# A transformer block on one core: its beginning rebuilt, and all its steps put in a new order

## What was changed

- **Loads in two queues.** ScalarE issues wqk in two halves, its bias, the factors and the ones; SP issues x of batch 0, the tables, wv, x of batch 1, wo, the biases, x of batch 2. The wqk split is in two, each waiting for its own half; VectorE's first table product waits for the tables.
- **Factors** are summed by TensorE, 16 fp32 products with the identity into one bank (*sum_factors*); GpSimd's adds are gone. *split_gate* waits for the sum.
- **xn by ScalarE**, four passes per batch with rstd as scale and *centre* (minus mean times rstd, a small VectorE step) as bias. TensorE's transposes wait for each pass. GpSimd keeps only the power; VectorE adds epsilon.
- **Stacks by direct copies.** Every block is copied out of parts, 24 copies of 64 KB per unit, and no copy waits for another. The eight rows of a copy lie four partitions apart. For the first unit SP issues high and middle of q, GpSimd high of k and low of q, ScalarE middle and low of k; all others SP. *stack* is now three steps per unit, one per part.
- **Rotate, rest and low of the second unit of batch 0** move to GpSimd. The ones come by DMA.
- **The first shift is of 4 heads** (*first_shift*), so scores can begin after 11 of the 44 maxima. Warm-up is 10 products, and 5 more (*keep_warm*) stand after turn_x.
- **A new order** of all steps. *store* is a step of its own. On SP: the three stack steps of batch 1's first unit stand ahead of those of batch 0's second unit; x of batch 3 ahead of batch 2's second unit; the second store of batch 0 behind the first copies of batch 3. On TensorE all of project_vg and turn_x of the next batch stand ahead of the first maxima; 16 scores stand ahead of the 23rd maxima; the last 14 maxima of batch 0 and the first ten of batch 1 have no scores between them.

```diff
-WARM_UP = 12
+WARM_UP = 10
+KEEP_WARM = 5
+FIRST_QUEUES = ((SYNC, GPSIMD), (SYNC, SCALAR), (GPSIMD, SCALAR))
+def stack_rows(place):
+    first = 4 * HALF * (place // 4) + place % 4
+    return slice(first, first + 4 * (HALF - 1) + 1, 4)
...
+def shift_heads(kind, b, u):
+    first = u * UH + (UH // 2 if (kind, b, u) == ("shift", 0, 0) else 0)
+    return slice(first, first + (UH // 2 if (b, u) == (0, 0) else UH))
...
         def place(eng, b, u, n, part, placed=None):
...
-            for half in range(2):
-                eng.dma_start(qk[b % PARITIES][n][row + half * HALF:row + (half + 1) * HALF,
-                                                  u * UH:(u + 1) * UH, :],
-                              parts[n * UR:(n + 1) * UR, u, part, half, :]
-                              ).then_inc(signal_of_place, 16)
+            for product, held in enumerate(STACKED_PARTS[n]):
+                if held == part:
+                    for half in range(2):
+                        eng.dma_start(qk[b % PARITIES][n][stack_rows(2 * product + half), u * UH:(u + 1) * UH, :],
+                                      parts[n * UR:(n + 1) * UR, u, part, half, :]
+                                      ).then_inc(placed, 16)
...
+                elif kind == "keep_warm":
+                    for _ in range(KEEP_WARM):
+                        pe.matmul(ring_ps[BANKS - 1][:, :], ident_bf[:], later_k[:], start=True, stop=True)
+                elif kind == "sum_factors":
+                    for k in range(KC):
+                        pe.wait_ge(s_fac[k], 16)
+                        for r in range(RANK):
+                            mm = pe.matmul(ps[:, k * C:(k + 1) * C], ident[:], fac[:, k, r, :],
+                                           start=(k == 0 and r == 0), stop=(k == KC - 1 and r == RANK - 1))
+                    mm.then_inc(done_pe[kind], 1)
                 elif kind == "project_vg":
+                    pe.wait_ge(taken["turn_x"], count("turn_x", b, KC - 1))
                     if b == 0 and i == 0:
-                        pe.wait_ge(s_split, 4)
+                        pe.wait_ge(s_split, count("split", 0, 2))
+                        pe.wait_ge(taken["sum_factors"], 1)
...
-                elif kind in ("rotate", "rest", "low") and b == 0:
+                elif kind in ("rotate", "rest", "low") and (b, i) == (0, 0):
                     rotary_step(dve, kind, b, i)
...
+                elif kind == "normalise":
+                    act.wait_ge(s_rstd, b + 1)
...
+                    for t in range(QT):
+                        act.activation(xn[:, t, :], xbuf[:, b % X_SLOTS, t, :], ACT.Identity,
+                                       bias=centre[:, t:t + 1], scale=rstd[:, t:t + 1]).then_inc(s_xn, 1)
+                elif kind == "split_gate":
+                    act.wait_ge(done_pe["sum_factors"], 1)
+                    act.activation(gate_split[:, 0], summed, ACT.Copy).then_inc(s_gate_high, 1)
...
+                    if i % (UP * EXP_CHUNKS) == (UP * EXP_CHUNKS // 2 if b == 0 and i < UP * EXP_CHUNKS else 0):
                         unit = i // (UP * EXP_CHUNKS)
                         pe.wait_ge(s_shift[b % PARITIES][unit], 16 * SHIFT_ROWS * (b // PARITIES + 1))
```

More of the change, by code:

```diff
@@ L131 @@
[L131 to L149, removed]
@@ L157, in plan @@
+VALUES_AT = (("values", (0, 2)), ("take_o", (0, 2)), ("turn_o", (0, 4)))
 def plan():
     steps = []
[L160 to L178, removed]
+    for b, chain in enumerate(CHAINS):
+        steps += [(time, (kind, b, i)) for kind, i, time in chain]
+        for g in range(GROUPS):
+            chunks = range(g * MAX_CHUNKS, (g + 1) * MAX_CHUNKS)
+            steps += timed([("maxima", b, i) for i in chunks], *MAXIMA[GROUPS * b + g])
+            steps += timed(attention_steps(b, g), *ATTENTION[GROUPS * b + g])
@@ new lines, in place @@
+        def place(eng, b, u, n, part, placed=None):
+            if part == 0:
+                eng.wait_ge(s_high, count("high", b, u))
+            elif part == 1:
+                eng.wait_ge(s_middle, count("middle", b, u))
+            else:
+                wait_rotary(eng, "low", b, u)
+            placed = placed or s_stack[b % PARITIES][u]
+            for product, held in enumerate(STACKED_PARTS[n]):
[4 more added lines that the diff above has]
+                                      ).then_inc(placed, 16)
@@ L368, in _ @@
                 elif kind == "stack":
-                    if b >= PARITIES:
-                        sp.wait_ge(done_pe["scores"], count("scores", b - PARITIES, (i + 1) * UP * EXP_CHUNKS - 1))
-                    stacked = s_stack[b % PARITIES][i]
-                    def repeat(n, part):
-                        sp.wait_ge(s_placed[part], 4 * 16 * (UNITS * b + i + 1))
-                        stack = qk[b % PARITIES][n][:, i * UH:(i + 1) * UH, :]
-                        first, *others = (g * HD for g, held in enumerate(STACKED_PARTS[n]) if held == part)
-                        for row in others:
-                            sp.dma_start(stack[row:row + HD], stack[first:first + HD]).then_inc(stacked, 16)
@@ L394, in _ @@
+                    if b >= PARITIES and part == 0:
+                        sp.wait_ge(done_pe["scores"], count("scores", b - PARITIES, (u + 1) * UP * EXP_CHUNKS - 1))
+                    for n in range(2):
+                        if (b, u) != (0, 0) or FIRST_QUEUES[part][n] == SYNC:
+                            place(sp, b, u, n, part)
+                elif kind == "store":
                     if b == B - 1:
@@ L448, in _ @@
                 elif kind == "project_qk":
[L449 to L450 removed]
+                    if b == 0 and i % 2 == 0:
+                        pe.wait_ge(s_split, count("split", 0, i // 2))
                     pe.wait_ge(taken["turn_x"], count("turn_x", b, KC - 1))
@@ L549, in _ @@
                 elif kind == "project_o":
+                    if b == 0 and i == 0:
+                        pe.wait_ge(s_split, count("split", 0, 3))
                     if b < B - 1:
@@ L945 @@
         "sin": sin,
+        "ones": np.full((SHIFT_ROWS, H * T // 2), TWO_ONES, np.float32),
     }
```

348 lines of the change are left out of this document (186 added, 162 removed).

## What the kernel has to compute

```
xn = layernorm(x)
q, k, v = split(xn @ Wqkv.T + bqkv)           # 16 heads of 16
q, k = rope(q), rope(k)
s = softmax(causal(q @ k.T / 4)) @ v          # per head, then joined
s = s @ Wo.T + bo
g = silu(sum_r(xn @ factors[r]) / sqrt(8) + bias)   # 8 factors, 256 x 256 each
out = x + s * g
```

## Where the time went without the edit

| | |
|---|---|
| time, median of 3 runs | 281.85 us (279.93, 281.85, 281.97) |
| the profiled execution | span 280.9 us from first to last instruction; no total of its own is listed, and the span lies between the runs |
| TensorE, weight load | busy 228.2 us, 142.9 us |
| VectorE, ScalarE, GpSimd | busy 201.8, 139.3, 118.6 us |
| mean granted clock | 0.918 |
| first product of the maxima | 44.78 us |

### Its profile

One profiled execution on the slowest core, in us unless ns is written; L12 is line 12 of the kernel. 1 busy time (PEld: TensorE's weight loads), 2 busy tenths in 40 slices (PEclk: granted clock), 3 DMA queues, 4 the chain that ended last, 5 costly groups with the idle time before them and its releaser, 6 DMA issues.

```text
span 280.9 us, 4735 instructions
## 1 busy us (share of the span) xinstructions
PE 228.2 (81%) x1672; PEld 142.9 (51%) x1672; DVE 201.8 (72%) x623; ACT 139.3 (50%) x259; POOL 118.6 (42%) x85
## 2 busy tenths in 40 slices
PE   6480446878896999999599599997599989999992
PEld 2350333354463665556475375645467546675662
DVE  2879882988977699899657389899145898861125
ACT  1403240022493566598336345678025849748950
POOL 4065780643744413783070156575070890016000
PEclk9986586989999799999999869999599999999998
DMA  6970885830496780267598300067585000002002
GB/s 199 359 245 19 105 101 74 99 55 2 66 100 81 84 124 5 41 81 92 63 105 128 99 0 2 22 93 103 87 103 128 0 3 2 2 1 79 0 2 75
DMA packets 16407, 21.28 MB, mean 76 GB/s; under 512 B 2240, under 2 KB 14912, under 8 KB 15616
## 3 DMA queue, kind: packets, MB, share of 16 engines
q1 hardware_dynamic: 15936, 20.59, 43.6%
q0 software_dynamic: 192, 0.26, 0.7%
q10 hardware_dynamic: 256, 0.13, 0.3%
HBM read 6.16 MB, written 2.10 MB: 29 GB/s over the span
## 4 chain that ended last, share of the span: by engine, by line
PE 36%; DVE 20%; DMA 20%; SPq 13%; ACT 5%; issue 3%; ACTq 2%; DVEq 0%
DMA stack_k<-parts 9%; PE o_ps L416 8%; DVE ring_ps L687 8%; SPq L343 8%; DMA stack_k<-stack_k 7%; PE ring_ps L494 6%; PE ring_ps L470 5%; PE ring_ps L460 5%; SPq L380 4%; PE ring_ps L453 4%; ACT probs L786 3%; DMA xbuf<-x 2%; PE ring_ps L426 2%; PE ring_ps L504 2%; DVE rotated L667 2%
## 5 line engine op out<-in xcount | busy, mean ns | idle before, releaser
L687 DVE CUSTOM_DVE_ANT_0 ring_ps<-ring_ps,later_k 128x512 f32<-128x512 f32 (+3 forms) x224 | 107.1, 541 | 27.3 <-PE ring_ps L470 26.5
L786 ACT ACTIVATE probs<-ring_ps 128x512 f32<-128x512 f32 x160 | 85.6, 613 | 28.6 <-PE ring_ps L504 26.1
L470 PE MATMUL ring_ps<-stack_k,stack_q 96*128 96x512 bf16 (+3 forms) x256 | 64.3, 313 | 18.7 <-DMA stack_k<-stack_k 15.7
L494 PE MATMUL ring_ps<-stack_q,stack_k 98*128 98x512 bf16 (+3 forms) x256 | 60.7, 306 | 4.5 <-DVE rowmax L687 3.8
L470 PEld LDWEIGHTS ring_ps<-stack_k,stack_q 96*128 96x128 bf16 x256 | 22.9, 101 | 39.4 <-issue 22.9
L460 PE MATMUL ring_ps<-wvg_sb,xnT 128*128 128x512 f32 x96 | 32.4, 487 | 11.9 <-DVE wvg_sb L603 11.9
L504 PE MATMUL ring_ps<-ident_bf,later_k 128*128 128x256 bf16 (+1 forms) x160 | 40.8, 255 | 0.0
L416 PE MATMUL o_ps<-probs,vaug 128*17 128x256 f32 (+3 forms) x496 | 36.1, 430 | 0.5 <-ACT probs L786 0.4
L494 PEld LDWEIGHTS ring_ps<-stack_q,stack_k 98*128 98x128 bf16 x256 | 23.1, 99 | 18.3 <-DVE rowmax L687 8.6
L453 PE MATMUL ring_ps<-xnT,wqk_sb 128*128 128x512 f32 x96 | 27.8, 443 | 4.7 <-DVE xnT L612 4.7
L687 DVE DVE_READ_ACCUMULATOR2_ANT rowmax<- 128x1 f32 x224 | 31.3, 140 | 0.0
(11 more groups left out here) (84 smaller groups left out, 303.6 us busy)
## 6 DMA issues: line engine op xcount, KB each, us to landing
stack_q<-stack_q SPq DMA_DIRECT2D x24, 128.0 KB
stack_k<-stack_k SPq DMA_DIRECT2D x24, 128.0 KB
stack_q<-parts SPq DMA_DIRECT2D x46, 64.0 KB
stack_k<-parts SPq DMA_DIRECT2D x46, 64.0 KB
probs<-factors SPq DMA_DIRECT2D x2, 1024.0 KB, 9.7
out<-result SPq DMA_DIRECT2D x8, 256.0 KB, 3.4
xbuf<-x SPq DMA_DIRECT2D x3, 512.0 KB, 8.3
xbuf<-x SPq DMA_DIRECT2D x2, 256.0 KB, 2.9
```

The source lines that it names most:

```text
L470: mm = pe.matmul(ps[:, s * width:(s + 1) * width], qk[b % 2][0][0:DOT_ROWS, h, tile * P:(tile + 1) * P], qk[b % 2][1][0:DOT_ROWS, h, 0:width],
L494: pe.matmul(ps[:, col:col + T - j * P], qk[b % 2][1][0:ROWS, h, j * P:(j + 1) * P], qk[b % 2][0][0:ROWS, h, j * P:T], start=(n == 0), stop ...
L687: last = dve.tensor_tensor_reduce(scores, scores, later_k[:, T - width:], 1.0, LOWEST, ALU.add, ALU.max, rowmax[:, tile, h:h + 1])
L786: act.activation(probs[:, pair % PROB_SLOTS, i % EXP_CHUNKS, :], ps[:, :], ACT.Exp, scale=float(HD) ** -0.5).then_inc(taken[kind], 1)
```

## On the chip

New time over old: 0.9461, so faster.

The changed kernel takes 265.95 us in the median (263.77 to 267.95) against 280.89 for the kernel before on the same chip: a ratio of 0.9461, 95% interval 0.9383 to 0.9539. Run again beside the later experiments it took 264.85, ratio 0.9475 (0.9423 to 0.9526). The prediction was 264, faster. Some executions run a few per cent slower than the others of their kernel: they count in the medians and not in the ratios, of e1 two of four are left and of e8 one, and a profile of such an execution (the first of the changed kernel, e1, e4, e8, e10) serves for rates and waits, and for times only where another run shows the same.

The account below looks back on a forecast made before the run. The prediction took the kernel as bound by TensorE, busy 81% of the span, with holes in it. Span 280.9 less 10.3 in the beginning and 7.7 in later holes gave 262.9, plus 0.95 to the median, 264 us; range 249 to 279.

Parts of the forecast that it names:

- 10.3 in the beginning: Up to batch 1's tenth maximum: work done at 92 us that the kernel before had done at 102.3.
- The last rival: Stack copies not faster: the gain is gone from 0.82 us a copy; 286 us at 75 GB/s, 295 at 66; chance 0.13.
- The start of the projection: First projection of batch 0, after loads, split and xn: to start at 12.0 us, against 12.42 before.
- up to 3 if ScalarE's queue backs up: ScalarE's seven first loads: issue until near 6 us; a backed-up queue would move all up to 3 later.
- Products, rotations, sum: First stack: projection products 3.6 us, two rotations 1.4, factor sum on TensorE 7.5, or 15 at 1.2 GHz.
- The first maxima: First maxima on TensorE: start at 32.5 us, set by TensorE's own work, 12.3 earlier than before.
- The 23rd maxima: Batch 0's second unit: start at 73 us, after 48 copies at 0.63 and landing 2.5; TensorE stalls about 7.
- The high part of batch 1: Ready at 40.7 us, after projection, rotations and split; the 48 copies on SP follow from there.
- The row of maxima: 22 maxima with five scores at VectorE's pace, 12.7 us, and ten of batch 1, 6.3: from 73 to 92.
- The later holes: TensorE's stack and VectorE waits from 137.59 on, with half clock, worth 15.4 us; half taken back, 7.7, for new waits.
- all holes go: Rival: the new order leaves none of the 15.4 us of later holes and adds none: 256 us, chance 0.20.
- The offset: End of the sum: the median of the runs is 0.95 us above the profiled span, so 262.9 becomes 263.85.

Follow-up runs that it names:

- e1: The changed kernel with the eight rows of each stack copy on adjacent partitions instead of four apart: 290.2 and 291.8 us.
- e8: The kernel before with stack blocks copied directly out of parts, 24 copies a unit, to adjacent partitions: 290.1 us in one execution.
- e4: The changed kernel with the two loads of ones issued by SP after its last load instead of by ScalarE: 263.99 us.
- e10: The changed kernel with the eight rows of a stack copy two partitions apart instead of four: 266.18 us, ratio 0.947 to the kernel before.
- e5: The changed kernel with the first gate's tanh written to the tile of results instead of over xn: 262.79 us.
- e7: The changed kernel with the factor sum cut to one product of eight per half, 2 of 16: 265.18 us.
- e9: The kernel before with its two-hop stack copies kept, but the rows of a block six partitions apart: 261.81 us, ratio 0.935.

## Looking back

### Why the prediction was right, and what in it was luck

The sum was 18.0 us of gain, 10.3 in the beginning and 7.7 later; measured were 1.7 and 15.9. Both terms were off by some 8 us, in opposite directions, and the time came out within 1%. That they cancelled is luck: the time was right, and the account of where it would come from was not. Two of its additions are off by 0.1 and 0.2 us (its own terms give 32.6 for 32.5 and 40.5 for 40.7), which changes nothing.

- **The mechanism that decides was named, and its price came out near.** The last rival, copies that are not faster, was to end at 286 for 75 GB/s, and e1, at 72 to 86, gave 290 to 292. But the rival put the whole loss ahead of the 23rd maxima, on stacks alone; in e1 TensorE waits for stacks and for the shift behind them too, so the two prices agree in part by luck. That a copy costs what its issue costs (0.63) held: in e5, whose list of issues is the same, the 48 run from 46.89 to 78.28, 0.65 each. What the prediction did not see is that this one number, the spacing of rows, is the whole gain: it counted the copies as a danger and the rebuilt beginning as the source.
- **The start of the projection** was the first step that failed: 12.0 forecast, 17.14 measured. The sum put "up to 3 if ScalarE's queue backs up" at nothing: the issue of the ones held 5.66 us, ScalarE was free at 9.39 instead of near 6, and the table load of 1.28 behind it was not in the sum. e4 gives 3.2 of it back.
- **Products, rotations, sum**: 3.04 for 3.6, 0.69 for 0.7, 7.07 for 7.5. But the factor sum alone did not set the rest: without it (e7) VectorE's half of the gate's weights starts only 0.8 us earlier (26.97 against 27.75). The first maxima came at 36.18 (32.5 forecast), and TensorE's own work set them, as said.
- **The 23rd maxima**: 73 forecast, 82.27 measured. The high part of batch 1 was ready at 46.73 instead of 40.7, so the copies landed near 80 (e5), and xn of batch 2, which waited for GpSimd's gate, cost 2.2 more: the gate's tanh lies over xn, a wait that the prediction did not price.
- **The row of maxima** at VectorE's pace, 19.0 forecast, took 100.56 - 82.27 = 18.3.
- **The later holes**: 7.7 of gain was forecast, since half of the 15.4 was to return; none returned. The waits that were to take their place (load of x for batch 3, the store ahead of VectorE's result) did not show: between 103 and 254 us no wait of TensorE of 0.2 us or more is left in the changed kernel. The rival "all holes go" was right for this part, and e9 shows why: at 66 ns a packet instead of 123 in the kernel before (25.2% of 16 engines over 259.4 us and 43.6% over 280.9, for 15936 packets each), no unit's stack is late, even in the old order.
- **The offset** of 0.95 between span and median was 1.6 to 1.9 between the span and the time of one execution in the runs here, so the profile of the kernel before is of an execution of some 282.7 us, not of a median one.

### What to carry to other kernels

When a DMA writes few partitions at a time, look at which partitions before the order of the queues: the DMA share at a given rate (0.58 for 72 to 86 GB/s against 0.37 for 103) shows it. A permutation of contraction rows, the same for both operands, changes nothing but row numbers in the kernel (e9). A gain at the start of a kernel passes to the end only if the next waits move with it, so follow each engine's queue to the next point where all of them meet. And a sum that comes out right may hide two wrong terms: compare it at a point of equal progress.

### What the runs showed of the hardware

- Copies of eight rows of 1 KB runs: in the windows above a KB costs 112 to 132 ns of a DMA engine's time with adjacent partitions, 59 with two or four apart (share x 16 / rate). Over all packets of the queue, loads included, it is 85 against 53 and 52 (32.6%, 22.4% and 22.2% of the engines for the same packets).
- With 64 KB copies to adjacent partitions in flight, small copies from another engine's queue came late: in e1 the first scores start 6.6 us after the issue of the first shift's 4 KB copies begins (62.20 to 68.79), in the changed kernel 2.9 (52.32 to 55.21), and e1's TensorE waits 6.5 us for the next.
- An engine that issues DMAs can stand in the issue: two loads of 32 KB held ScalarE for 5.66 us behind loads already queued; behind SP's loads (e4) they took 2.73.
